# Three graph layers: the nodes' half of the first product ahead of the edge chain, weight units that hold both output halves

**Profiler page.** The page is one execution under the profiler, slowest core; times in us unless marked ns, Lnnn a source line. Parts: engine busy times, 40 slices in busy tenths (PEclk is TensorE's granted clock), DMA queues, the critical chain, the costliest instruction groups (busy, mean ns, idle before and its releaser), DMA issues.

```text
span 255.6 us, 3564 instructions
## 1 busy us (share of the span) xinstructions
PE 237.8 (93%) x1318; PEld 189.9 (74%) x1328; DVE 201.6 (79%) x419; ACT 136.0 (53%) x206; POOL 35.5 (14%) x34
## 2 busy tenths in 40 slices
PE   7999989997999999999997999899999999999990
PEld 4587888787969996885884969675565578899770
DVE  0967999869986998799997788859842538979894
ACT  3155595767983799315563654972232215867100
POOL 4000000650065006500000000000000000092000
PEclk9999999999999999999997999999999999999997
DMA  7999999881988399999729545017063006600001
GB/s 266 405 342 363 421 412 408 332 341 33 383 339 297 104 364 422 412 404 386 324 92 420 231 150 222 0 56 296 0 246 124 0 3 235 258 3 0 1 0 62
DMA packets 12573, 58.52 MB, mean 229 GB/s; under 512 B 2630, under 2 KB 3078, under 8 KB 12422
## 3 DMA queue, kind: packets, MB, share of 16 engines
q1 hardware_dynamic: 12556, 58.30, 59.1%
HBM read 57.82 MB, written 0.47 MB: 228 GB/s over the span
## 4 chain that ended last, share of the span: by engine, by line
PE 58%; DVE 27%; issue 6%; ACT 5%; POOL 2%; POOLq 0%; DVEq 0%
PE bank L461 10%; PE bank L643 5%; PE bank L631 5%; PE bank L633 5%; DVE lows L1307 5%; PE bank L499 4%; DVE nodes L1454 3%; PE bank L501 3%; PE bank L434 3%; PE bank L503 3%; PE bank L891 3%; DVE highs L1486 3%; POOL rstd L404 2%; DVE norm L1365 2%; DVE lows L1486 1%
## 5 line engine op out<-in xcount | busy, mean ns | idle before, releaser
L1307 DVE TENSOR_TENSOR lows<-ring,highs 128x1536 fp32r<-128x1536 f32 x24 | 48.9, 2069 | 1.2 <-ACT highs L1015 1.1
L1015 ACT CAST highs<-ring 128x1536 fp32r<-128x1536 f32 x30 | 42.4, 1481 | 5.0 <-DMA ring<-in_stream 5.0
L631 PE MATMUL bank<-highs,act_parts 128*128 128x384 f32 x108 | 37.2, 345 | 2.4 <-DVE lows L1307 2.4
L633 PE MATMUL bank<-lows,act_parts 128*128 128x384 f32 x108 | 36.5, 338 | 0.0
L404 POOL TENSOR_TENSOR rstd<-veps,mhalf 128x1 f32<-128x1 f32 x9 | 4.9, 550 | 205.6 <-DVE veps L1357 205.6
L434 PE MATMUL bank<-warm 128*128 128x512 bf16 x86 | 24.3, 417 | 2.2 <-POOL warm L385 1.3
L461 PE MATMUL bank<-ring,actT 128*128 128x384 f32 x72 | 24.9, 497 | 0.0
L1078 ACT CAST lows<-ring 128x1536 fp32r<-128x1536 f32 x14 | 20.1, 1485 | 7.3 <-PE bank L503 5.3
L631 PEld LDWEIGHTS bank<-highs,act_parts 128*128 128x128 f32 x108 | 20.3, 188 | 3.7 <-DVE lows L1307 3.4
L410 POOL TENSOR_TENSOR lows<-ring,highs 128x1536 fp32r<-128x1536 f32 x6 | 20.8, 3472 | 10.4 <-DVE act_parts L1425 5.5
L461 PEld LDWEIGHTS bank<-ring,actT 128*128 128x128 f32 x72 | 13.8, 196 | 9.1 <-issue 1.1
(11 more groups left out here) (245 smaller groups left out, 463.4 us busy)
## 6 DMA issues: line engine op xcount, KB each, us to landing
ring<-in_stream SPq DMA_DIRECT2D x65, 768.0 KB, 7.1
ring<-in_edge SPq DMA_DIRECT2D x2, 768.0 KB, 8.2
region<-in_att SPq DMA_DIRECT2D x1, 1024.0 KB, 4.6
att_c<-in_att SPq DMA_DIRECT2D x1, 768.0 KB, 14.4
pair<-in_att SPq DMA_DIRECT2D x1, 768.0 KB, 9.1
region<-in_att SPq DMA_DIRECT2D x1, 768.0 KB, 6.5
ring<-in_edge SPq DMA_DIRECT2D x1, 640.0 KB, 10.8
x<-in_x SPq DMA_DIRECT2D x1, 384.0 KB, 3.1
```

The source lines that it names most:

```text
L631: pe.matmul(bank_[:, 0:HALF], high, highs_r[:, b:b + HALF], start=False, stop=True, skip_group_check=True)
L633: mm = pe.matmul(bank_[:, 0:HALF], high, lows_r[:, b:b + HALF], start=False, stop=True, skip_group_check=True)
L1015: act.copy(highs_r[:, u], ring[:, u]).then_inc(sem("weight_high"), 1)
L1307: v.tensor_tensor(lows_r[:, u], ring[:, u], highs_r[:, u].bitcast(F32), ALU.subtract).then_inc(sem("weight_low"), 1)
```

**Old kernel.**

| | us |
|---|---|
| median of 3 runs (lowest, highest) | 256.78 (256.15, 257.0) |
| the profiled execution: its time, its span | 257.43, 255.6 |
| TensorE matmuls busy | 237.8 (93%) |
| VectorE busy | 201.6 (79%) |
| ScalarE busy | 136.0 (53%) |
| GpSimd busy | 35.5 (14%) |

**Computes.**

```python
nodes = node_features @ Wn.T + bn
edge_proj = edge_features @ We.T + be
for l in range(3):
    msgs = nodes[src] + nodes[dst] + edge_proj
    agg = segment_sum(msgs, dst, num_segments=n)
    combined = concatenate([nodes, agg], axis=-1)      # 128 x 1536
    h = combined @ W1[l].T + b1[l]                     # 128 x 768
    h = relu(layernorm(h, ln_g[l], ln_b[l]))           # rsqrt(var + eps)
    nodes = h @ W2[l].T + b2[l] + nodes
```

**Modification.** Units 0 to 5 of a layer hold two blocks of 128 inputs for both output halves, fetched as two pieces per partition; the nodes' half of W1 is units 0 to 2, the aggregate's units 3 to 5. TensorE takes the nodes' products first. In layer one they stand between the pieces of the edge chain, the node bias is a row product ahead of the node projection, and the edge bias is a third product in the edge projection (before, VectorE added it). The six chunks of the normalised hidden rows go to six banks, and the update works by chunk, with half of the next transposes in it. A unit's place is filled again once that unit was read. VectorE subtracts all nine units of layers one and two; GpSimd keeps one unit of layer three and one of the stage behind it. Two masks move from the start into the wait for the deviation. Epsilon is added to the second moment of the first half's statistics, and the operation that added it to the variance goes.

```diff
 def layer_low(l, j):
 
-    if j == REGION - 1:
-        return "pool_low", 2 * l + 1
-    if j == 2 and l > 0:
-        return "pool_low", 2 * l
-    order = [0, 1, 2] if l == 0 else [0, 1]
-    order += [3, 4, 5, 6, 7]
-    return "weight_low", (7 * l + 1 if l else 0) + order.index(j) + 1
+    if l >= 2 and j == 2:
+        return "pool_low", l - 1
+    return "weight_low", (0, REGION, 2 * REGION, 3 * REGION - 1)[l] + j - (1 if l >= 2 and j > 2 else 0) + 1
...
-        chunk_bank = [[s[0][:, HALF:HALF + P], s[1][:, HALF:HALF + P], T[0][:, 0:P], T[0][:, P:2 * P],
-                       T[1][:, 0:P], T[1][:, P:2 * P]] for s in spare_banks]
+        chunk_bank = [[s[0][:, HALF:HALF + P], s[1][:, HALF:HALF + P], T[0][:, 0:P], T[1][:, 0:P],
+                       h[0][:, 0:P], h[1][:, 0:P]] for s, h in zip(spare_banks, hidden_banks)]
...
+            def load_layer(l, j):
+
+                if j >= 6:
+                    load(l * REGION + (PRELUDE + j), j * UNIT, j)
+                    return
+                first = PRELUDE + l * REGION + j // 2
+                sp.dma_start(ring[:, j * UNIT:(j + 1) * UNIT].rearrange("p (o n) -> p o n", o=2),
+                             stream_in[first:first + 4:3, :, j % 2 * D:(j % 2 + 1) * D].rearrange("o p n -> p o n")
+                             ).then_inc(sem(f"weights{j}_in"), 16)
+
...
+            load_layer(0, 0)
+            sp.dma_start(blka[:, :], blka_in).then_inc(sem("blka_in"), 16)
             load_edges(0)
-            sp.dma_start(blka[:, :], blka_in).then_inc(sem("blka_in"), 16)
-            sp.dma_start(cols[:, :], cols_in).then_inc(sem("cols_in"), 16)
-            for i in range(1, EDGE_PARTS):
-                load_edges(i)
...
-            for j in range(REGION):
-                if j < PRELUDE:
-
...
+            for i in range(1, EDGE_PARTS):
+                load_edges(i)
+            load_first(3)
+            load_layer(0, 1)
...
+            for j in range(2, REGION):
                 if j == REGION - 3:
...
+                load_layer(0, j)
...
-                sp.wait_ge(sem("hidden_read" if j < 6 else "update_read"),
-                           2 * l + 1 + (j // 3 if j < 6 else int(j > 6)))
-                sp.wait_ge(sem(f"weights{j}_in"), 16 * l + (32 if j < PRELUDE else 16))
+                sp.wait_ge(sem("unit_read"), REGION * l + j + 1)
+                sp.wait_ge(sem(f"weights{j}_in"), 16 * (l + 1))
...
+                    load_layer(l + 1, j)
...
                 pool.wait_ge(sem("ln_var"), n + 1)
-                pool.tensor_tensor(rstd[:, :], veps[:, :], mhalf[:, :], ALU.pow).then_inc(sem("ln_rstd"), 1)
...
-                pool.wait_ge(sem("hid_low"), 2 * (l + 1))
-                subtract_high(l + 1, 2)
+                if l > 0:
+                    pool.wait_ge(sem("hid_low"), 2 * (l + 1))
+                    subtract_high(l + 1, 2)
             for n in range(LAYERS, LAYERS + 4):
...
+                pe.matmul(A[half][:, 0:HALF], onesf[0:1, :], node_bias[:, half * HALF:(half + 1) * HALF],
+                          start=True, stop=False)
+            products(U_WN, A[0], actT, KC, 0, HALF, range(KC), halves_of_actT(1), after_rows=True, stop=True
+                     ).then_inc(sem("node_proj"), 1)
+            products(U_WN, A[1], actT, KC, 1, HALF, range(2), after_rows=True)
...
+            def node_highs(l, ks):
+
+                for k in ks:
+                    if k % HC == 0:
+                        pe.wait_ge(sem("act_high"), 2 * l + (1 + k // HC))
+                    if k % 2 == 0:
+                        layer_unit(l, k // 2)
+                    for half in range(2):
+                        mm = high_pair(hidden_banks[l][half], layer_high[:, k, :], hidden_block(k, half),
+                                       start=(l == 0 and k == 0))
+                    if k % 2 == 1:
+                        mm.then_inc(sem("unit_read"), 1)
...
+            def aggregate_products(l):
+
+                for k in range(KC):
+                    if k % HC == 0:
+                        pe.wait_ge(sem("agg_high"), 2 * l + (1 + k // HC))
+                    if k % 2 == 0:
+                        layer_unit(l, 3 + k // 2)
+                    for half in range(2):
+                        mm = high_pair(hidden_banks[l][half], agg_high[:, k, :], hidden_block(KC + k, half))
+                    if k % 2 == 1:
...
-                        cc = half * HC + c
-                        mm = pe.matmul(spare_banks[l][half][:, c * P:(c + 1) * P], nodes[:, cc * P:(cc + 1) * P],
-                                       mixT[:, :], start=True, stop=True)
-                    mm.then_inc(sem("agg_psum"), 1)
-
...
+                    pe.wait_ge(sem("hidden_norm"), HC * l + (1, 2, 2, 3, 3, 3)[c])
...
+                for c in range(HC):
+                    chunk(c)
+                highs(0)
+                for c in range(HC, KC):
+                    chunk(c)
+                for k in range(1, 3):
+                    highs(k)
+                highs(3, [1])
+                highs(3, [0]).then_inc(sem("unit_read"), 1)
+                lows(0, 0)
+                highs(4)
+                highs(5, [0]).then_inc(sem("unit_read"), 1)
+                lows(0, 1)
+                highs(5, [1]).then_inc(sem("unit_read"), 1)
+                lows(1, 0)
+                node_transposes(l + 1, 0)
+                lows(1, 1)
+
+            node_transposes(0, 0)
+            products(U_WN, A[1], actT, KC, 1, HALF, range(2, KC), after_rows=True, stop=True
+                     ).then_inc(sem("node_proj"), 1)
+            pe.wait_ge(sem("one_hots"), 2)
+            edge_counts()
+            node_transposes(0, 1)
+            node_highs(0, range(2))
+            pe.wait_ge(sem("cnt"), 1)
...
+            def edge_projection(cs):
+
+                for c in cs:
+                    o_ = A[2 + c // HC][:, (c % HC) * P:(c % HC + 1) * P]
+                    for k in range(2):
+                        o = place(U_WE) + k * D + c * P
+                        pe.matmul(o_, ring[:, o:o + P], edge_sumT[:, k, :], start=(k == 0), stop=False)
...
+            pe.transpose(A[3][:, 2 * P:3 * P], edge_sum[:, P:2 * P], ident[:, :]).then_inc(sem("graph_T"), 1)
+            mix(0, 1)
+            pe.wait_ge(sem("edge_sumT"), 1)
+            pe.wait_ge(sem("edge_bias"), 1)
+            arrived(U_WE)
+            edge_projection(range(HC))
+            node_highs(0, range(2, 4))
+            edge_projection(range(HC, KC))
+            node_highs(0, range(4, KC))
+            node_lows(0, range(2, KC))
+            pe.wait_ge(sem("rows_ready"), 32)
...
+            update(0)
             for l in range(1, LAYERS):
...
-
...
-                for c in range(HC):
-                    cc = half * HC + c
-                    mm = pe.transpose(T[half][:, c * P:(c + 1) * P], nodes[:, cc * P:(cc + 1) * P], ident[:, :])
-                mm.then_inc(sem("actT_psum"), 1)
-            late_project(U_Q, A[0:2], (act_high, act_low), "q_proj", ready=
+                mix(l, 0)
+                node_transposes(l, 1)
+                node_highs(l, range(HC))
+                mix(l, 1)
...
+            for c in range(KC):
+                ins = act.activation(edge_bias[:, c, :], ident[:, :], ACT.Copy, scale=cols[:, COL_BE + c:COL_BE + c + 1])
+            ins.then_inc(sem("edge_bias"), 1)
+            node_high(0, 0)
...
+
+            def copy_edge_term(half):
+
+                act.wait_ge(sem("edge_proj"), half + 1)
+                act.copy(edge_term[:, half * HC:(half + 1) * HC, :].rearrange("p k n -> p (k n)"),
...
+            def half_stats(half, src, n):
+
+                step(v.bn_stats(stats[:, 6 * half:6 * half + 6], src))
+                if half == 0:
+
+                    step(v.tensor_scalar(stats[:, 2:3], stats[:, 2:3], n * EPS, None, ALU.add))
+
+            def row_variance(n):
+
+                v.bn_aggr(mv[:, :], stats[:, :]).then_inc(sem("ln_var"), 1)
+                v.wait_ge(sem("ln_var"), n + 1)
...
+            def half_of(t, half):
```

More of the change, by code:

```diff
@@ L561, in _ @@
             transposes(x, T, "actT_psum")
-            keep_warm(A[3], W_WEIGHTS)
             pe.wait_ge(sem("constants"), 2)
+            pe.wait_ge(sem("node_bias_in"), 32)
             for half in range(2):
[L565 to L603, removed]
@@ L621, in _ @@
[L621 to L633, removed]
-                                   start=False, stop=True, skip_group_check=True)
-                return mm
@@ new lines, in mix, with high_pair @@
+            def mix(l, half):
+                for c in range(HC):
+                    cc = half * HC + c
+                    mm = pe.matmul(spare_banks[l][half][:, c * P:(c + 1) * P], nodes[:, cc * P:(cc + 1) * P],
+                                   mixT[:, :], start=True, stop=True)
+                mm.then_inc(sem("agg_psum"), 1)
+            def high_pair(bank_, high, at, start=False):
```

(181 more changed lines are left out.)

329 lines of the change are left out of this document (145 added, 184 removed).

**Predicted.** From the first products to layer three's end, TensorE and VectorE's subtractions of rounded weights were taken to set the time in turns. Terms -3.5, +0.5, -1.0, -2.0 and -1.0 sum to -7.0: 256.8 to 249.8 us, range 246.0 to 254.0.

**Outcome.** Slower: a run takes 2.4% more time than it did.

The changed kernel took 262.54 us (median of 4 runs, 261.18 to 263.59), the kernel before beside it 256.5 us: ratio 1.0244, 95% interval 1.0198 to 1.0291, about 6 us slower. The profiled execution took 261.72 us with a span of 259.9 us.

A forecast was written before the change was run, and what follows sets the result against it.

The forecast's parts named there:

- Layer one, forecast at -3.5 us: Layer one: nodes' products run while the edge chain is made; idle products, TensorE's aggregate wait and some edge-term work go: -3.5 us.
- Layers two and three, forecast at +0.5 and -1.0: Two: subtractions before statistics +3.4, the 2.90 one -1.2, waits -1.7, so +0.5. Three: as many subtractions, nodes' products first, -1.0.
- The way in which the forecast said it could end slower: VectorE late at statistics, later edge features eat layer one's gain, layers two and three cost 2 us each: 258 us; slower 0.12.
- Behind layer three, forecast at -2.0: Layer three's update takes the next stage's second unit in VectorE's idle time; most of a 2.42 us subtraction leaves the path.
- The epsilon operation, forecast at -1.0 behind the layers: The operation (0.15 us and its step) leaves nine deviations, six of them behind the layers: -1.0 us there.
- Contention: VectorE's subtraction takes 1.70 us alone, but took 3.64 and 2.42 where GpSimd's of 3.46 ran or could run beside it.

**Why the prediction was wrong.**

It said 7 us faster (249.8 us, 246 to 254); the kernel was 6 us slower, 262.54 us.

**The main cause.** The change put two delays of its own on the path of TensorE, and TensorE's granted clock fell behind each.

At the start the node projection now stands behind the row products of its bias, and ends at 18.05 us instead of 14.78. Of these 3.3 us, 1.4 are the row products: the projection starts at 8.08 us instead of 6.66, and the wait for the rows' data only took the place of idle products. Another 1.5 us are the lower clock, 0.57 from 8 to 12 us: the projection's products take 9.65 us instead of 8.11. The last 0.3 are three transposes that now stand between them. With the rows moved behind the projection's products, where TensorE did not wait for them, the first normalisation still came 2.9 us later than in the kernel without the rows and otherwise the same (47.63 and 44.69).

In layers two and three VectorE subtracts all units of W2, which no hidden product reads, before it takes the statistics of the hidden rows: the normalisation starts 3.6 and 3.3 us after the last hidden product, where it was 1.7 before, and in layer two the clock falls to 0.80 and 0.77 in the two stretches that follow. Layer two of the kernel before, its last hidden products and its normalisation:

```profile
68.26 2.28 PE L643 MATMUL bank<-highs,act_parts 128*128 128x384 f32 x12
...
72.24 1.45 DVE L1365 TENSOR_SCALAR norm<-bank,mv,rstd 128x128 f32<-128x128 f32 x3 [0.67 <-POOL rstd L404]
```

With the last of these subtractions moved behind the statistics (and the next layer's second unit behind the nodes) the kernel took 258.72 us, with the bias and its wait left out alone 260.81, with both 255.04: 7.5 us less than the changed kernel, and 0.5% under the kernel before (ratio 0.9950, 0.9912 to 0.9988). With both delays kept and only idle products added, the clock was 1.00 in both places and the kernel took 259.10: the lower clock is 3.4 us of the 6.0 lost by the medians, and 2.2 of 5.9 by the traces up to the end of the layers. In the run with both edits the bias, 1.52 us of row products, is left out as well, so the 7.5 us hold that too. The best version that leaves nothing out, with the subtractions moved and the rows behind the projection, took 257.88 us (ratio 1.0045, 1.0007 to 1.0084), so no version of the change that does all the work was faster than the kernel before.

**Layer one, forecast at -3.5 us, came out at +2.3** (first normalisation at 47.75 instead of 45.48). The step that failed: the sum counted idle products, TensorE's wait for the first aggregate and some edge-term work as time won, and had no term for the work that the change gives to TensorE, the row products of the node bias and the products of the edge bias. The stretch of the kernel before says how much room there was (columns: PE first, then PEld, DVE, ACT, POOL, clock, DMA share, GB/s):

```profile
8.00:44.00 36.00, 35.05 (x210) 29.10 (x210) 31.25 (x37) 21.39 (x21) 0.00 (x0) 1.00 1.02 392
```

TensorE was busy for 35.05 of 36 us, and 2.43 of these are nine idle products: some 3.4 us could be filled at most, about what the forecast counted as won. The next rows go from the last product of the projection to the last hidden product, before and after; the second of each pair holds one kind of operation alone (PE, PEld, clock, DMA share, GB/s), the idle products before and the products of the edge bias after:

```profile
14.78:43.69 28.91, 27.96 (x186) 24.92 (x187) 24.99 (x33) 19.29 (x20) 0.00 (x0) 1.00 1.02 389
14.78:43.69 28.91, 2.43 (x9) 0.90 (x10) 1.00 1.02 389
18.05:45.80 27.75, 26.86 (x184) 24.82 (x184) 23.32 (x23) 18.94 (x21) 0.00 (x0) 1.00 1.02 389
18.05:45.80 27.75, 2.32 (x12) 1.82 (x12) 1.00 1.02 389
```

The idle products went, but twelve operations for the edge bias, which VectorE had added, came in their place; they overlap their neighbours, and by the starts of the operations around them they take some 1.3 us. The stretch became 1.2 us shorter, not 3.5. No run left the edge bias with VectorE, so this price is read from the trace alone. And the start, which the sum did not hold at all, went through almost whole: without the bias and its wait the projection ended 3.4 us earlier and the first normalisation 2.9 us, which is only 0.6 us ahead of the kernel before.

**Layers two and three, forecast at +0.5 and -1.0, came out at +2.4 and +1.1** (nodes to nodes: 29.1 instead of 26.8, and 26.4 instead of 25.3). The mechanism was there: from the nodes to the last hidden product it took 14.9 us instead of 16.2, and 13.9 instead of 14.7, as the nodes' products fill the wait. What the sum lacked is the place of the last subtractions: it counted two more of them in layer two, and not that in both layers the three of W2 stand ahead of the statistics, though none is needed there. That gave +1.9 and +1.6 us; with the last of them moved behind, layer two's normalisation started 1.65 us earlier. The update of layer two then took 10.6 us instead of 8.9. With idle products in the wait and the clock at 1.00 it took 9.4, so about 1.2 us are the lower clock and 0.5 the new order of the update, which took 9.4 instead of 8.9 in layer one too. The way in which the forecast said it could end slower, VectorE late at the statistics, is what happened; its price for layer one was too low, as the bias rows were in no version of the sum.

The Trainium skill, on the page "TensorE: Matmul & The Clock Gate" in "HAM oscillation — how this bites in real kernels", says that a wait between groups of products can let TensorE fall back to half clock, so that the next group starts slow; the trace agrees in layer two (a wait of 2.13 us, then 0.80 and 0.77), and in layer three a wait of 1.70 us was followed by 1.00. The run with the bias rows moved behind the projection does not fit a wait as the only reason: TensorE was busy for 2.00 of each 2 us from 8 to 18 us there, and the clock was 0.69 and 0.50 in the next two stretches. The same kernel without the rows had a clock of 1.00 there. What it is about the rows that the clock fell for is open.

**Behind layer three, forecast at -2.0, came out at -0.4.** The subtraction of 2.42 us did leave the place behind the nodes, but VectorE now waits there 1.92 us for two copies of ScalarE. A term was counted as won without the next wait behind it.

**The epsilon operation, forecast at -1.0 behind the layers, is not shown to be worth anything.** With that part alone in the kernel before the ratio was 0.9979 (0.9945 to 1.0012). The aggregate is followed by the normalisation 0.11 us sooner, where the sum took some 0.17 per deviation (1.0 us for six), and the new operation stands between the two halves' statistics, where it costs 0.19 us when both halves are ready together, as in layers two and three of the changed kernel.

**Contention was priced right.** With GpSimd's subtractions gone from most layers, VectorE's take 1.75 us everywhere, and four more of them cost VectorE nothing in total: 48.1 us for 28 instead of 48.9 for 24.

**What to carry to other kernels.**

Before filling a wait that the chain of waits shows on one engine, add up the idle time and the idle products of the engine that should do the filling in that stretch (here 3.4 of 36 us), and take off the work that the change itself moves to it (here some 1.3 us of edge bias). On an engine as full as that, a delay ahead of the stretch goes through almost whole, 2.9 of 3.4 us here. When work is handed from one engine to another, place it by its first reader: a subtraction that the update reads does not belong ahead of the statistics that start the update. And price a new delay of TensorE with the clock behind it: at the start 1.4 us of row products came with 1.5 us of lower clock, in layer two 1.9 us of waiting with 1.2.

**What the runs showed of the hardware.**

One-row products count as busy TensorE time on the page, but a stretch at the lower clock followed them in three kernels: in the changed kernel, behind rows at 6.55 to 8.08 us and a wait of 1.34 us (0.57 from 8 to 12 us); in the run with only the subtractions moved, behind rows at the same time and a wait of 0.72 us (0.84, 0.50 and 0.81 in the stretches of 2 us from 8 to 14 us); and, with the rows moved behind the projection to 10.2 and 15.4 us, from about 18.8 us (0.69 and 0.50 in the two stretches up to 22 us), with no wait before them. In the kernel that differs from the last one only by the rows and the place of the wait for their data the clock was 1.00 there, and with six idle products ahead of the early rows it stayed at 1.00 too. Each of these is one profiled execution, and what it is about the rows is not shown.

The attention stage has such a stretch of its own in some kernels and not in others: a clock of 0.70 from 135 to 140 us in the kernel before, 1.00 in the changed kernel, 0.50 from 140 to 145 us in the run without the bias. The span from the addition of the input to the end was 145.9, 144.3 and 147.2 us in these three. In the run with idle products added the clock was 1.00 there again, and that span 144.3. What brings the stretch about is not shown.
